# Self-attention in paired fp32r layout, with its first half's maxima inside the last cross-attention unit and its second half's max matmuls issued twice

## The diff under test

Self-attention takes cross-attention's layout: two fp32r parts, four products on 32 rows, and two heads in the two 64-row halves of the array. The max tiles of the first half (`m0`, 32 tiles of two heads) and the rows of its first unit are issued in the last cross-attention unit, from its key tile 20 on, one per key tile as a rule; the negated maxima of all four groups are kept. In the second half a max tile holds two heads and one block of 512 keys, and each such pair of matmuls is issued twice on the same operands into the same place (`for r in (1, 0, 1, 0)`). The mask of the max pass is four matmuls of 64 rows on a diagonal tile; the mask of the score pass is a GpSimd `affine_select` on the exps. The layernorms from the way on take the reciprocal root on VectorE by integer arithmetic and three refinements instead of ScalarE's Sqrt. The first half's way steps stand at key tiles 3, 4, 11 and 12 of the last cross-attention unit (before: 5, 8, 20, 23), and the second half's steps use the two shared PSUM slots. The rows that hold the shift and the ones are set by GpSimd memsets instead of DMA.

The diff, cut to its core:

```diff
             if u == LAST:
-                items += [("pair", u, kt, t) for t in range(PAIRS)] + held
+                early = EARLY_MAXIMA.get(kt, [])
+                items += [("pair", u, kt, 0)] + early[:1] + [("pair", u, kt, 1)] + early[1:] + held
...
-            if u == UNITS - 1 and kt in SQRT_AT:
-                items.append(("sqrt", SQRT_AT.index(kt)))
     return items + [("values", LAST, KT - 1, 2), ("end", LAST), ("out", LAST)]
 
 
-WAY_AT = (5, 8, 20, 23)
-SQRT_AT = (11, 17)
+WAY_AT = (3, 4, 11, 12)
+EARLY_FROM = 20
+
+
+def early_maxima():
+
+
+    tiles = []
+    for g in range(NG):
+        slots = [("m0", g, (qb, t)) for qb in range(QB) for t in range(PAIRS)]
+        tiles += [slots[0:2]] + [[x] for x in slots[2:]]
+        tiles[-1].append(("m0parts", g))
+        if g == 1:
+            tiles.insert(len(tiles) - len(slots) + 2, [("m0rows", 0)])
+    assert EARLY_FROM + len(tiles) <= KT
+    return {EARLY_FROM + k: x for k, x in enumerate(tiles)}
+
+
+EARLY_MAXIMA = early_maxima()
...
+def slots2(half):
+
+    return [(qb, t, c) for qb in range(QB) for t in range(PAIRS) for c in range(half + 1)]
+
+
+def own_keys_last(slots):
+    return sorted(slots, key=lambda x: x[2])
+
+
+def width2(half, qb, c):
+
+    return ((qb + 1) * P, True) if c == half else (QH, False)
...
+        Q20, K20, Q21, _, K21 = shared(("Q20", [P, H // 2, QH], F32R), ("K20", [P, H // 2, QH], F32R),
+                                       ("Q21", [P, H // 2, QH], F32R), ("between", [P, B1 - 3 * H * QH], BF16),
+                                       ("K21", [P, H // 2, QH], F32R))
+        q2s, k2s = (Q20, Q21), (K20, K21)
...
                         .then_inc(S["q_zero"], 1)
+
+            def fixed_rows(dst, value):
+                for r in range(2):
+                    for t in range(0, H // 2, 2):
+                        pool.memset(dst[64 * r + TERMS:64 * r + 64, t:t + 2, :].bitcast(F32), value)\
+                            .then_inc(S["fixed2"], 1)
+
+            pool.wait_ge(S["av_done"], APU * (UNITS - 2))
+            fixed_rows(Q20, 0.0)
+            fixed_rows(K20, 1.0)
+            for t in ("q2stored", "k2stored"):
+                pool.wait_ge(S[t], 16)
+            fixed_rows(Q21, 0.0)
+            pool.wait_ge(S["av_done"], APU * UNITS)
+            fixed_rows(K21, 1.0)
+            pool.wait_ge(S["fixed2"], 32)
+
+            for what, u, x in ITEMS2:
+                if what != "score" or x[1] != PAIRS - 1:
+                    continue
+                g, half = unit2(u)
+                kt = x[0]
+                if kt < half * QB:
+                    continue
+                c0, a = cols2(half, kt), ABASE2[u] + kt
+                pool.wait_ge(S["exp_done"], SBASE2[u] + HG * (kt + 1))
+                block = PR[:, a % STEP, :, c0:c0 + P]
+                pool.affine_select(block, block, [[0, HG], [1, P]], ALU.is_ge, 0.0, base=0, channel_multiplier=-1)\
+                    .then_inc(S["causal"], 1)
...
-                if what == "sqrt":
-                    ln_sqrt(3 + u, half_blocks[0])
-                    act.activation(exp_warm[:, :], cols[:, 0:1], ACT.Exp)
...
+                    link(dve.tensor_scalar(t.bitcast(I32), v.bitcast(I32), 1, None, ALU.logical_shift_right))
+                    link(dve.tensor_scalar(r.bitcast(I32), t.bitcast(I32), -1.0, 1597463007.0, ALU.mult, ALU.add))
+                    refine(r, t, v)
+                    refine(r, t, v)
+                refine(r, t, v)
...
+                    dve.tensor_reduce(PM[:, 2 * t:2 * t + 2, qb, u:u + 1], ps[:, 0:2, 0:(qb + 1) * P], AX.X, ALU.max)\
+                       .then_inc(S["m0_free"], 1)
...
-                    dve.tensor_reduce(C32[:, h, qb:qb + 1], tile[:, 0:w], AX.X, ALU.max, negate=True)\
+                    dve.tensor_reduce(PM2[:, 2 * pair:2 * pair + 2, qb, c], ps[:, bank:bank + 2, 0:w], AX.X, ALU.max)\
                        .then_inc(S["p1_free"], 1)
...
+            def mask_pair(bank, w):
+
+                for part in range(2):
+                    for r in (1, 0):
+                        row = slice(64 * r, 64 * r + 64)
+                        eye, mask = (identb, maskq) if part == 0 else (swapped[:, 0, :], swapped[:, 1, :])
+                        i = pe.matmul(ps[:, bank + r, w - P:w], eye[row, :], mask[row, :], start=False, stop=True,
+                                      skip_group_check=True, tile_position=(64 * r, 0))
+                return i
...
+                    pair_rows(2 * (n % 2), C3).then_inc(S["p1_ready"], 1)
+                if what == "m0":
+                    qb, t = item[2]
+                    n = M0_USE[item]
+                    if n == 0:
+                        for k in ("q2_in0", "k2_in0"):
+                            pe.wait_ge(S[k], 16 * 8)
+                        pe.wait_ge(S["fixed2"], 16)
+                        pe.wait_ge(S["swapped_in"], 16 * 4)
+                        pe.wait_ge(*ways[0][5][3:])
+                        pe.wait_ge(*ways[0][6][3:])
+                    else:
+                        pe.wait_ge(S["m0_free"], n)
+                    for r in (1, 0):
+                        row = slice(64 * r, 64 * r + 64)
+                        pe.matmul(ps[:, r, 0:(qb + 1) * P], Q20[row, PAIRS * u + t, qb * P:(qb + 1) * P],
+                                  K20[row, PAIRS * u + t, 0:(qb + 1) * P], start=True, stop=True, tile_position=(64 * r, 0))
+                    mask_pair(0, (qb + 1) * P).then_inc(S["m0_ready"], 1)
+                if what == "m0rows":
+                    pe.wait_ge(S["m0_parts"], u + 1)
+                    pe.wait_ge(S["m0_free"], M0_USE[item])
+                    pair_rows(0, C30[:, u]).then_inc(S["m0_ready"], 1)
                 if what == "score":
...
-                    h, qb = divmod(x, QB)
-                    head = g * HG + h
-                    q0 = (half * QB + qb) * P
+                    qb, t, c = x
+                    w, diagonal = width2(half, qb, c)
                     fill(n)
-                    for a in range(0, q0 + P, 512):
-                        w = min(512, q0 + P - a)
-                        pe.matmul(ps[:, bank + a // 512, 0:w], q2s[half][0:PROD, head, qb * P:(qb + 1) * P],
-                                  k2s[a // QH][0:PROD, head, 0:w], start=True, stop=True)
-                    pe.matmul(ps[:, bank + q0 // 512, q0 % 512:q0 % 512 + P], identb[:, :], maskq[:, :],
-                              start=False, stop=True, skip_group_check=True).then_inc(S["p1_ready"], 1)
+                    for r in (1, 0, 1, 0):
+                        row = slice(64 * r, 64 * r + 64)
+                        i = pe.matmul(ps[:, bank + r, 0:w], q2s[half][row, PAIRS * g + t, qb * P:(qb + 1) * P],
+                                      k2s[c][row, PAIRS * g + t, 0:w], start=True, stop=True,
+                                      tile_position=(64 * r, 0))
+                    if diagonal:
+                        i = mask_pair(bank, w)
+                    i.then_inc(S["p1_ready"], 1)
                 if what == "rows":
-                    pe.wait_ge(S["max_parts"], UNITS + u + 1)
-                    maxima_rows(n, bank)
...
-                    i = pe.matmul(ps[:, score_bank(n), c0:QH], k2s[kt // QB][0:ROWS2, g * HG + h, k0:k0 + P],
-                                  q2s[half][0:ROWS2, g * HG + h, c0:QH], start=True, stop=True)
-                    if kt >= half * QB:
-                        i = pe.matmul(ps[:, score_bank(n), c0:c0 + P], identb[:, :], maskk[:, :],
-                                      start=False, stop=True, skip_group_check=True)
-                    i.then_inc(S["s_ready"], 1)
+                    for r in range(2):
+                        n = SBASE2[u] + HG * kt + 2 * t + r
+                        pe.wait_ge(S["exp_done"], n - 2)
+                        row = slice(64 * r, 64 * r + 64)
+                        pe.matmul(ps[:, score_bank(n), c0:QH], k2s[kt // QB][row, PAIRS * g + t, k0:k0 + P],
+                                  q2s[half][row, PAIRS * g + t, c0:QH], start=True, stop=True, tile_position=(64 * r, 0))\
+                          .then_inc(S["s_ready"], 1)
                 if what == "values":
                     a = ABASE2[u] + x
                     c0 = cols2(half, x)
                     pe.wait_ge(S["exp_done"], SBASE2[u] + HG * (x + 1))
+                    if x >= half * QB:
+                        pe.wait_ge(S["causal"], QB * u + x - half * QB + 1)
                     if x == 0:
                         pe.wait_ge(S["acc_copied"], UNITS + u)
                     for h in range(HG):

```

More of the change, by code:

```diff
@@ L28 @@
 U32 = mybir.dt.uint32
+I32 = mybir.dt.int32
 ALU = mybir.AluOpType
@@ L233, in order2 @@
             items.append(("way", stage, 0))
+            if stage in WAY_PORTS:
+                now = max(now, slot[0]) + 900
             dve = max(dve, now) + way[stage][1]
+            if stage in WAY_PORTS:
+                slot = [slot[1], dve + HANDOVER]
             stage += 1
```

(75 more changed lines are left out.)

268 lines of the change are left out of this document (135 added, 133 removed).

## The program it belongs to

```python
x = x + cross_attention(layernorm(x), ctx, ctx)          # 1024 queries, 6404 keys, softmax, output projection
h = layernorm(x)                                         # input of the block below
nx = layernorm(h) * ln1_w + ln1_b
h1 = h + causal_attention(nx)                            # 1024 queries and keys, 16 heads, softmax(q k / sqrt(8)), key <= query
moe = sum over 8 experts of gate_e * (gelu(n2 @ fc1_e + b1_e) @ fc2_e + b2_e)   # n2 = layernorm(h1); top-2 gates
return x + (h1 + moe)
```

## The kernel as it stood

| what | us |
|---|---|
| median of 3 runs (1548.94 to 1561.64) | 1556.49 |
| the profiled execution, its own time | 1551.91 |
| its span in the trace | 1550.1 |
| busy: TensorE matmul / VectorE / ScalarE / GpSimd | 1424.1 / 1226.4 / 1059.2 / 66.1 |
| self-attention's max reduces (line 1039, 128 of them), busy | 91.8 |
| exp of the last cross-attention unit (line 689, 100 of them), busy | 95.0 |

### Profiler output for the unedited kernel

One profiled execution on the slowest core, in us unless ns is written; L12 is line 12 of the kernel. 1 busy time (PEld: TensorE's weight loads), 2 busy tenths in 40 slices (PEclk: granted clock), 3 DMA queues, 4 the chain that ended last, 5 costly groups with the idle time before them and its releaser, 6 DMA issues.

```text
span 1550.1 us, 26997 instructions
## 1 busy us (share of the span) xinstructions
PE 1424.1 (92%) x11216; PEld 566.5 (37%) x11216; DVE 1226.4 (79%) x1438; ACT 1059.2 (68%) x1879; POOL 66.1 (4%) x80
## 2 busy tenths in 40 slices
PE   5678889999999999999999999999889688888999
PEld 3344333333333333333333333333222343333333
DVE  5899979999999999999999999996220767853433
ACT  1110578888888888888888888887888244675333
POOL 8000600000000000000000000000000000000000
PEclk7575799999999999999999999999999587999999
DMA  6131430000034000005200001000024170000000
GB/s 221 57 97 34 65 48 1 1 8 1 1 45 49 1 8 1 1 2 65 29 1 8 1 2 23 1 1 1 1 38 55 36 157 10 0 1 1 1 0 14
DMA packets 25112, 42.34 MB, mean 27 GB/s; under 512 B 4382, under 2 KB 16646, under 8 KB 24350
## 3 DMA queue, kind: packets, MB, share of 16 engines
q1 hardware_dynamic: 24526, 39.83, 13.1%
q10 hardware_dynamic: 464, 0.79, 0.2%
HBM read 30.90 MB, written 9.70 MB: 26 GB/s over the span
## 4 chain that ended last, share of the span: by engine, by line
DVE 50%; PE 42%; ACT 4%; issue 3%; DMA 1%; ACTq 0%; SPq 0%; DVEq 0%
DVE PM L932 43%; PE ps L1140 11%; PE ps L1105 8%; PE ps L1094 4%; PE ps L1456 4%; PE ps L1425 3%; DVE C L1039 3%; ACT PR L689 2%; PE ps L1414 2%; PE ps L1381 2%; PE ps L1118 2%; PE ps L1400 2%; ACT flat L748 1%; PE ps L1224 1%; ACT PR L632 1%
## 5 line engine op out<-in xcount | busy, mean ns | idle before, releaser
L932 DVE TENSOR_REDUCE PM<-ps 128x2 f32<-128x1024 f32 (+1 forms) x832 | 971.4, 1184 | 42.4 <-PE ps L1094 37.1
L632 ACT ACTIVATE PR<-ps 128x512 f32<-128x512 f32 (+3 forms) x1592 | 841.8, 583 | 186.2 <-PE ps L1105 104.8
L1094 PE MATMUL ps<-KS,QU 64*128 64x512 f32 (+1 forms) x1664 | 576.2, 471 | 35.4 <-DVE PM L932 23.6
L1105 PE MATMUL ps<-QU,KS 64*128 64x512 f32 x1400 | 514.1, 447 | 0.0
L1140 PE MATMUL ps<-PR,Vf 128*32 128x256 f32 (+1 forms) x6000 | 508.2, 409 | 2.9 <-issue 2.5
L1105 PEld LDWEIGHTS ps<-QU,KS 64*128 64x128 f32 x1400 | 212.1, 186 | 291.0 <-ACT PR L632 272.0
L1094 PEld LDWEIGHTS ps<-KS,QU 64*128 64x128 f32 x1664 | 234.8, 197 | 80.1 <-DVE PM L932 46.2
L1140 PEld LDWEIGHTS ps<-PR,Vf 128*32 128x32 f32 x6000 | 120.5, 108 | 262.9 <-issue 146.3
L1039 DVE TENSOR_REDUCE C<-ps 128x1 f32<-128x128 f32 (+7 forms) x128 | 91.8, 753 | 29.4 <-PE ps L1383 28.1
L689 ACT ACTIVATE PR<-ps 128x1024 f32<-128x1024 f32 x100 | 95.0, 1024 | 13.7 <-PE ps L1118 13.7
L760 ACT ACTIVATE PR<-ps,b1c 128x512 f32<-128x512 f32 x64 | 43.9, 687 | 82.4 <-PE ps L1425 82.4
(11 more groups left out here) (159 smaller groups left out, 632.7 us busy)
## 6 DMA issues: line engine op xcount, KB each, us to landing
KS<-kparts SPq DMA_DIRECT2D x24, 400.2 KB
kparts<-K SPq DMA_DIRECT2D x12, 512.0 KB, 3.2
ctxT<-in_ctxT SPq DMA_DIRECT2D x12, 256.0 KB, 4.7
KS<-kparts SPq DMA_DIRECT2D x96, 32.0 KB
flat<-q2parts SPq DMA_DIRECT2D x18, 128.0 KB
flat<-k2parts SPq DMA_DIRECT2D x18, 128.0 KB
flat<-in_fc1T SPq DMA_DIRECT2D x1, 2048.0 KB
flat<-in_fc2T SPq DMA_DIRECT2D x1, 2048.0 KB
```

The lines of the kernel that those rows point to most:

```text
L632: act.activation(dst, src, ACT.Exp).then_inc(S["exp_done"], 1)
L932: dve.tensor_reduce(PM[:, 2 * t:2 * t + 2, qb, i], ps[:, bank:bank + 2, 0:cwidth(i)], AX.X, ALU.max)\
L1094: return pe.matmul(ps[:, use_bank(n) + r, 0:cwidth(i)], QU[row, u % 3, t, qb * P:(qb + 1) * P], keys[g % 2][row, t, i * CW:i * CW + cwidth ...
L1105: pe.matmul(ps[:, score_bank(n), :], keys[(u // NHALF) % 2][row, t, kt * P:(kt + 1) * P], QU[row, u % 3, t, :], start=True, stop=True, til ...
```

## A guess before measuring

No engine was taken as full in self-attention's first half; handovers and turns on VectorE set its time. 1556 - 49 + 12 + 5 - 5 + 4 = 1523, taken as 1519 us for fewer handovers, range 1494 to 1546.

## On the chip

The edit cost 2.0% of the run time.

The changed kernel takes 1583.25 us (1575.07 to 1587.97), the one before 1554.72 us with the runs beside it; the ratio is 1.020, with a 95% interval of 1.0159 to 1.0241. The profiled execution of after, the longest of its four, took 1587.97 us; its span is 1586.2 us.

What follows compares the result with a forecast made beforehand.

Steps and rivals of the forecast that it cites:

- The reduces "go to the last cross-attention unit, where VectorE is nearly idle and ScalarE sets the pace": Last cross-attention unit: takes the 64 reduces moved out of self-attention's first half; only 5 us charged, for tiles on TensorE.
- The 64 reduces leave the first half, 49 us: Self-attention's first half, 1204 to 1286 us: removing the reduces saves 31.0 us busy and 18.4 us idle, together 49 us.
- 12 us for the part of the second half's staging that now shows: Second half's maxima: projecting, splitting, storing and loading operands is no longer hidden; 12 us charged, including a GpSimd memset.
- 5 us for the added tiles between the last unit's pairs, 5 us back for ScalarE's table loads: Last cross-attention unit: added TensorE tiles cost 5 us; four Sqrt and Exp table loads leaving ScalarE return 5 us.
- 4 us net for the second half, with its repeated matmuls: Self-attention's second half, 1286 to 1376 us: 28 us of overlapped repeats, wide score mask matmuls gone; 4 us net charged.
- The rival: the second half turns TensorE-bound by the repeats, about 1576 us: Second half: repeats without overlap cost 57 us, giving about 1576 us; slower by over 1% had chance 0.07.

## Afterwards

### Why the prediction was wrong

1519 us was forecast, 37 us less than the 1556.49 us first measured before, and 1583.25 us was measured, a loss of 2.0%. The main cause is that the moved maxima and the second half's maxima wait for operands that are still on their way: TensorE stands in three waits for DMA of 17.7, 14.2 and 6.6 us, 38.5 us in all, and because it takes its items in order, everything behind them stands too. With the operands loaded early from data already in memory (cross-attention's queries and keys in place of self-attention's; the stores stay), the kernel took 1529.36 us, 1.3% faster than before.

- **The reduces "go to the last cross-attention unit, where VectorE is nearly idle and ScalarE sets the pace".** This is the step that failed. It asked which engine had room, and not when the tiles' inputs are there. The maxima of the first half need the queries and keys that this same unit's way steps produce, stored to memory and loaded back replicated; from the first load's issue that took 27 us. The first moved tile was placed at key tile 20; TensorE came to it 17.7 us before the last load had landed, and ScalarE, which sets this unit's pace, was idle for 17.9 us. The unit took 133.2 us instead of 115.6. With only the first half's operands loaded early it took 112.8 us. The forecast had no term for this wait. The trace of before shows the like staging as slow: between 1140 and 1200 us, with the last cross-attention unit undisturbed, the DMA engines were 42% busy for 60 us. It cost nothing there, since the first tile that needed the operands came at 1205 us.
- **The 64 reduces leave the first half, 49 us.** Right in kind, too large in size. With the operands there, the stretch to the end of the first half took 62.0 us instead of 96.4, a gain of 34 us; with the real staging it took 88.0 us.
- **12 us for the part of the second half's staging that now shows.** Mis-sized: the two waits in that stretch are 20.8 us, and with only the second half's operands loaded early it is 24.0 us shorter. The kernel's model of the order of issue allows 11.5 us (`staging = 11500`, 16000 before) from the last way step to the first max tile of the second half; from the first store's issue to the landing it took 43.8 us. TensorE's clock goes with the waits: 0.71 in the stretch with them, 0.81 without these two, 0.92 without all three.
- **5 us for the added tiles between the last unit's pairs, 5 us back for ScalarE's table loads.** Better than that: without the wait the unit is 2.8 us shorter than before, although it holds 32 more max tiles.
- **4 us net for the second half, with its repeated matmuls.** This step failed too: 131.2 us instead of 111.7. It was worked out from 1286 to 1376 us of before, and the loss lies almost all behind that, in the last two of the half's four units: 26.9 us instead of 20.2 in the third, at a granted clock of 1.00 in both kernels, and 29.5 instead of 18.0 in the last, at 0.51 instead of 1.00. It had 28 us of repeats all but made up for by the score masks that go, to which it gave no price; in before these masks' matmuls are busy 12.9 us in the second half. It was not the repeated matmuls: taken out alone they left the kernel at 1580.87 us, and with early loads at 1533.73 us against 1529.36. By the medians it was not the order in pairs either: issuing the score tiles one head at a time as well gave 1526.85 us. Nor was it, for the most part, the waits, since the stretch is 126.4 us without them. In the last unit the clock is the larger part: with early loads the same instructions took 4.13 us for a key tile at the lower level and 2.66 at the upper one, and before took 2.46 at the upper one. Why the clock falls there, and what of the new layout and order costs the third unit its 6.7 us, stays open.
- **The rival: the second half turns TensorE-bound by the repeats, about 1576 us.** Near the measured time for the wrong reason. TensorE was busy 110.9 of 131.2 us there, but with each pair issued once the kernel was no faster beyond the noise (1580.87 us).

The sum as measured, on the two profiled executions: +17.6 (last cross-attention unit) - 8.4 (first half) + 19.5 (second half) + 5.2 (expert layers, whose first 16 us ran at a clock of 0.72, 1.00 before) + 2.1 (ahead of that unit) = +36.0 us; the medians differ by 28.5. The waits account for the first and for the missing part of the second; taking them out brought 54 us between the medians. The third is shown to be neither the repeats nor, for the most part, the staging; of its last unit's part most is the clock.

### What to carry to other kernels

Before work is moved to an earlier stretch because an engine is idle there, find the last thing that it reads and when that lands: production, store and load, taken from the trace at the real transfer. On an engine that issues in order, a tile placed too early doesn't wait alone; it stops whatever the stretch was really limited by. And a rival whose time fits isn't shown by the time: taking the suspected cost out alone told the two apart. Last, a forecast for a stretch has to be read from all of it: here the rows of the second half stopped 33 us ahead of its end, and most of the time was lost behind them.

### What the runs showed of the hardware

The replicating loads keep the 16 DMA engines half busy: in after, between 1122 and 1150 us, when nothing else of weight is moved, the DMA share is 0.51 at 90 GB/s:

```profile
1122.00:1150.00 28.00, 9.67 (x68) 3.00 (x66) 0.00 (x0) 10.39 (x11) 7.23 (x8) 0.74 0.51 90
```

Each of these loads writes 8 partitions. The Trainium skill, "DMA: Bandwidth & Descriptors", section "Why a DMA increments its semaphore by 16 and not by 1", says that a transfer is spread over the largest number of engines, up to 16, that divides the slowest dimension of both sides. By that rule a load of 8 partitions gets 8 engines, and the share of 0.51 agrees; which engines were used was not looked at.

TensorE can be nearly always busy and still be granted its lower level: the last unit of after, with paired fp32r scores and no max tiles, had TensorE busy 26.6 of 29.5 us at a granted clock of 0.51; the same unit before, with bf16 scores on 99 rows and mask matmuls, had it busy 15.9 of 18.0 us at 1.00. The Trainium skill, "TensorE: Matmul & The Clock Gate", section "HAM oscillation — how this bites in real kernels", tells of a kernel whose matmuls start at the low clock after each wait for a DMA. The trace of after agrees: behind the wait of 17.7 us, from 1149.5 to 1155.0 us, the granted clock was 0.50, and the stretches with the waits have 0.92 and 0.71, against 1.00 and 0.92 without them. But a wait for a DMA isn't needed for it: before, the first half ran at 0.75 with no such wait. The last unit has none either, and why its clock is low in some kernels (0.50 to 0.51) and not in others (0.80, 1.00) was not found.

Half the clock did not double the time: for the same instructions a key tile of self-attention's last unit took 4.13 us at a granted clock of 0.50 and 2.66 us at 1.00, 1.55 times as long (in the kernel with early loads, where the clock rose within the unit).
